# Convolution in token rows with broadcast taps, and weight splits and layer kernel moved into the attention

**Profile.** The page is one execution under the profiler, slowest core; times in us unless marked ns, Lnnn a source line. Parts: engine busy times, 40 slices in busy tenths (PEclk is TensorE's granted clock), DMA queues, the critical chain, the costliest instruction groups (busy, mean ns, idle before and its releaser), DMA issues.

```text
span 805.0 us, 14560 instructions
## 1 busy us (share of the span) xinstructions
PE 743.2 (92%) x4860; PEld 589.1 (73%) x4860; DVE 639.3 (79%) x1404; ACT 469.4 (58%) x917; POOL 365.2 (45%) x342
## 2 busy tenths in 40 slices
PE   4688888986698999999999999999999999999997
PEld 3466666774576878878877877877788878878885
DVE  4487777776787788889898988899687887978776
ACT  1465666565454566676666665675565656655553
POOL 4265765565868624697776456244022111202200
PEclk7699999999699999999999999999999999999998
DMA  6000000004010001010110101010100101011041
GB/s 184 1 1 2 2 2 2 2 2 158 4 52 2 16 39 53 1 53 0 53 44 9 53 0 54 1 55 0 53 24 31 53 1 54 0 53 52 0 129 29
DMA packets 15351, 26.63 MB, mean 33 GB/s; under 512 B 2368, under 2 KB 11584, under 8 KB 13120
## 3 DMA queue, kind: packets, MB, share of 16 engines
q1 hardware_dynamic: 15296, 25.91, 9.6%
HBM read 23.68 MB, written 2.23 MB: 32 GB/s over the span
## 4 chain that ended last, share of the span: by engine, by line
PE 73%; POOL 10%; DVE 9%; ACT 4%; issue 4%; DMA 0%; DVEq 0%; ACTq 0%; POOLq 0%
PE bank L637 59%; POOL PR L1347 3%; PE bank L518 2%; PE bank L476 2%; POOL ST L1352 1%; PE bank L449 1%; PE bank L442 1%; PE bank L668 1%; DVE hf L1220 1%; DVE hlo L1225 1%; DVE stats L1014 1%; POOL rows L1417 1%; POOL rstd L1341 1%; DVE xn L1023 1%; DVE og L1110 1%
## 5 line engine op out<-in xcount | busy, mean ns | idle before, releaser
L960 ACT ACTIVATE sa<-bank 128x512 f32<-128x512 f32 x256 | 152.4, 596 | 200.1 <-PE bank L637 196.2
L1220 DVE TENSOR_TENSOR hf<-bank,sa 128x512 f32<-128x512 f32 x256 | 176.2, 688 | 86.4 <-PE bank L637 65.5
L1225 DVE TENSOR_TENSOR hlo<-hf,hhi 128x512 fp32r<-128x512 f32 x256 | 182.4, 713 | 0.0
L933 ACT ACTIVATE hhi<-hf 128x512 fp32r<-128x512 f32 x256 | 159.8, 624 | 10.9 <-DVE hf L1220 10.4
L637 PE MATMUL bank<-xhi,W1hi 128*128 128x512 f32 x256 | 109.1, 426 | 5.1 <-POOL xlo L1484 3.4
L1347 POOL TENSOR_TENSOR PR<-PR,CAUS 128x512 f32<-128x512 f32 x64 | 83.8, 1330 | 48.3 <-ACT PR L830 48.2
L637 PE MATMUL bank<-xhi,W3hi 128*128 128x512 f32 x256 | 101.5, 396 | 0.5 <-DVE hf L1220 0.5
L637 PE MATMUL bank<-hhi,W2hi 128*128 128x512 f32 x256 | 100.9, 394 | 1.0 <-DVE hlo L1225 1.0
L637 PE MATMUL bank<-xhi,W1lo 128*128 128x512 f32 x256 | 101.3, 396 | 0.0
L637 PE MATMUL bank<-xhi,W3lo 128*128 128x512 f32 x256 | 101.3, 396 | 0.0
L637 PE MATMUL bank<-xlo,W3hi 128*128 128x512 f32 x256 | 101.0, 395 | 0.0
(11 more groups left out here) (144 smaller groups left out, 1306.0 us busy)
## 6 DMA issues: line engine op xcount, KB each, us to landing
GB<-gate_rows SPq DMA_DIRECT2D x16, 1024.0 KB, 4.7
X<-x SPq DMA_DIRECT2D x8, 256.0 KB, 4.6
ST<-w SPq DMA_DIRECT2D x2, 1024.0 KB, 6.8
out<-X SPq DMA_DIRECT2D x8, 256.0 KB, 6.6
RP<-rope SPq DMA_DIRECT2D x1, 1024.0 KB, 5.4
gate_rows<-GS SPq DMA_DIRECT2D x16, 8.0 KB, 1.3
Wqkg<-wqkg SPq DMA_DIRECT2D x1, 192.0 KB, 3.7
ID<-ident SPq DMA_DIRECT2D x1, 64.0 KB, 2.6
```

The lines of the kernel that those rows point to most:

```text
L933: nc.scalar.activation(hs[k % 4][0][:], hf[k % 2][:], ACT.Copy)\
L960: nc.scalar.activation(sa[k % 2][:], bank[k % 2][:], ACT.Silu)\
L1220: tt(hf[k % 2][:], bank[2 + k % 2][:], sa[k % 2][:], ALU.mult)\
L1225: tt(hs[k % 4][1][:], hf[k % 2][:], hs[k % 4][0][:].bitcast(F32), ALU.subtract)\
```

**Old kernel.**

| what | value |
|---|---|
| time, median of 3 runs | 809.35 us (807.51 to 810.37) |
| profiled execution, its own time and its span | 806.92 us, 805.0 us |
| busy of the span: TensorE, VectorE, ScalarE, GpSimd | 92%, 79%, 58%, 45% |
| granted TensorE clock, mean | 0.967 of full speed |
| attention, from 100 to 130 us: busy of 30 us, TensorE, VectorE, ScalarE, GpSimd | 25.23, 24.86, 17.42, 18.61 us |
| mixture, from 640 to 680 us: busy of 40 us, the same engines | 40.00, 31.45, 24.67, 7.05 us |
| TensorE's longest single waits after 60 us | 6.5 us at L518 for GpSimd's mask (L1347); 3.7 us for VectorE's og (L1111); 3.4 us at L637 for GpSimd's xlo (L1484) |
| xlo on GpSimd (L1484), mean of its 16 | 1.45 us |

**Reference program.**

```python
# L is 8 here: the convolution runs over the batch axis, the same taps for every token
def _L0_attn_b_ref(x, log_dt, log_A_real, A_imag, B, C, D):
    k = _ssm_kernel(log_dt, log_A_real, A_imag, B, C, L)        # (128 channels, 8 taps)
    u = jnp.transpose(x, (1, 2, 0))
    y = irfft(rfft(u, n=2 * L) * rfft(k, n=2 * L), n=2 * L)[..., :L]
    return jnp.transpose(y + u * D[None, :, None], (2, 0, 1))

x = x + attention(_layernorm(x), ...)     # rope, 16 heads with decay, group norm, gate, projection
x = x + ffn(_layernorm(x), ...)           # softmax router, top 2 of 4 experts, 128 -> 512 -> 128
x = x + _L0_attn_b_ref(_layernorm(x), ...)
x = x + ffn(_layernorm(x), ...)           # the same weights again
```

**Change tried.**

- The convolution works on token rows. The norm xns (two buffers) goes straight into `push`; the taps K go out to DRAM as `k_rows` and come back broadcast to all partitions as KB, so that each product is a tensor_tensor with a broadcast operand in place of a tensor_scalar. The transposes `turn` and `convolved` and ScalarE's copy `turned` are gone, and `s_residual` reads CV from SBUF.
- The weights come into a buffer RAW of their own, one after the other, at the start, and are split in twelve pieces, during attention steps 0 to 5: high on ScalarE, low on VectorE.
- The layer kernel is a generator, of which GpSimd takes up to four pieces in each attention step.
- In the attention the norm is applied on ScalarE with a scale and a bias (GpSimd makes the bias), `mix_v(n - 1, 3)` and `read_y` come earlier in their step, and the statistics of n+3 come ahead of the group statistics. `m_root(0)` comes after two masks of the last attention step instead of before it.

```diff
-        W1raw, W3raw = (ST[:, i * E * F:(i + 1) * E * F].rearrange("p (e f) -> p e f", e=E)
-                        for i in range(2))
-        W2raw = VE[0][:].rearrange("p c i h -> p (c i) h")
+        RAW = alloc(ctx, "RAW", [P, E, F])
...
+        KB = alloc(ctx, "KB", [P, B, C])
+        CV = alloc(ctx, "CV", [P, B, NC, C])
...
@@ sync @@
-            sp.wait_ge(made["sq"], NC * B)
-            sp.wait_ge(made["sk"], NC * B)
-            sp.dma_start(W1raw, w1.rearrange("e d f -> d e f")).then_inc(w_in[0], 16)
-            sp.dma_start(W3raw, w3.rearrange("e d f -> d e f")).then_inc(w_in[1], 16)
-            sp.wait_ge(pv_done, NC * (B - 1))
-            sp.dma_start(W2raw, w2.rearrange("e (m f) d -> f (e m) d", f=P)).then_inc(w_in[2], 16)
+            for i, src in enumerate(weights):
+                dst = RAW[:] if i < 2 else RAW[:].rearrange("p e (m d) -> p (e m) d", d=C)
+                if i:
+                    sp.wait_ge(w_lo[i - 1], E)
+                sp.dma_start(dst, src).then_inc(w_in[i], 16)
...
+            sp.wait_ge(k_ready, 1)
+            sp.dma_start(k_rows.rearrange("(d c) -> c d", c=C), K[:],
+                         allow_slow_non_contiguous=True).then_inc(k_out, 16)
+            sp.wait_ge(k_out, 16)
+            sp.dma_start(KB[:].rearrange("p d c -> p (d c)"), k_rows.partition_broadcast(P))\
+                .then_inc(k_in, 16)
...
@@ tensor @@
+                if behind:
+                    mix_v(n - 1, 3)
                 if far:
                     front_T(n + 2)
                 if ahead:
                     stack("sq", n + 1, 0)
-                if behind:
-                    mix_v(n - 1, 3)
...
-            def turn(b):
...
-                    mm = pe.transpose(bank[7][:, c * P:(c + 1) * P], xns[:, c, :], ID[:])
...
-            def convolved(b):
...
-                    mm = pe.transpose(bank[6][:, cs], CV[:, b, cs], ID[:])
...
-                mixture_step(n, p, tail_at(n - 1), front_at(n + 1), turn_at(n - 1))
+                mixture_step(n, p, tail_at(n - 1), front_at(n + 1))
...
@@ scalar @@
+            def high(i, e):
+                act.wait_ge(w_in[i], 16)
+                nc.scalar.activation(weight_part(i, 0, e), RAW[:, e, :], ACT.Copy).then_inc(w_hi[i], 1)
...
+                if n + 3 < B:
+                    a_apply(n + 3)
...
+                whole = n in (0, 2, 4)
+                step(n, {e: lambda e=e: high(n // 2, e) for e in range(E)} if whole else {})
...
@@ vector @@
                 if now:
                     mask(n, 0)
-                if behind:
-                    group_a(n - 1)
                 if farther:
                     a_stats(n + 3)
                 beside(0, extra)
+                if behind:
+                    group_a(n - 1)
...
+            def low_part(i, e):
+                dve.wait_ge(w_hi[i], e + 1)
+                tt(weight_part(i, 1, e), RAW[:, e, :], weight_part(i, 0, e).bitcast(F32),
+                   ALU.subtract).then_inc(w_lo[i], 1)
...
             def s_residual(b):
-                dve.wait_ge(s_y, b + 1)
-                add_to_x(b, bank[6], x3_done)
+                dve.wait_ge(cv_done, b + 1)
+                add_to_x(b, CV[:, b].rearrange("p c h -> p (c h)"), x3_done)
...
@@ gpsimd @@
             def layer_root(m):
-                inverse_root(a_ve, m, rstd[:], veps[:], NC, a_rs)
+                if m:
+                    pool.wait_ge(a_xn, m)
+                root_and_shift(a_ve, m, rstd[:], veps[:], mv[:, :, 0], 0, a_rs)
...
                # in step: one next(kernel) after mask(n, 1), one after mask(n, 2), two after mask(n, 3)
+                if now:
+                    next(kernel, None)
...
             def push(b, count, first_=0):
                 if first_ == 0:
-                    pool.wait_ge(s_xT, b + 1)
+                    pool.wait_ge(s_xn, b + 1)
+                    pool.wait_ge(k_in, 16)
...
-                    o, k = CV[:, b + d, :], K[:, d:d + 1]
+                    o, k = CV[:, b + d], KB[:, d:d + 1, :].to_broadcast([P, NC, C])
...
-                        own.link(ts(term[d % 2][:], x_, k, None, ALU.mult))
+                        own.link(tt(term[d % 2][:], x_, k, ALU.mult))
                         a = tt(o, o, term[d % 2][:], ALU.add)
...
-            m_root(0)
-            step(B - 1, {2: lambda: low_part(0, W1, W1raw), 3: lambda: (low_x(0, 0), exps(0))})
+            step(B - 1, {0: lambda: m_root(0), 3: lambda: (low_x(0, 0), exps(0))})
             m_root(1)
             group_root(B - 1)
-            terms = kernel_terms()
-            kernel_powers(*terms, lambda: (low_x(1, 1), exps(1)))
+            for _ in kernel:
+                pass
+            low_x(1, 1)
+            exps(1)
```

More of the change, by code:

```diff
@@ L139, in build @@
         bank = [ctx.enter_context(nc.psum_tensor(f"bank{i}", [P, 512], F32)) for i in range(8)]
+        k_rows = nc.dram_tensor("k_rows", (B * C,), F32, kind="Internal").ap()
         gate_rows = nc.dram_tensor("gate_rows", (2, P * NC * E), F32, kind="Internal").ap()
@@ L176, in build @@
         xs = [[alloc(ctx, f"x{s}0", [P, T], F32R) for s in ("hi", "lo")]]
-        GB = [alloc(ctx, "GB0", [P, E, T])]
+        W2 = [alloc(ctx, f"W2{s}", [P, NCH, C], F32R) for s in ("hi", "lo")]
+        RAW = alloc(ctx, "RAW", [P, E, F])
+        rows = alloc(ctx, "rows", [P, 56, NS])
+        BC4 = alloc(ctx, "BC4", [P, 4, NS])
+        DD = alloc(ctx, "DD", [P, 1])
+        DT = alloc(ctx, "DT", [P, 1])
+        L2 = alloc(ctx, "L2", [P, B, 2, NS])
+        tmp = alloc(ctx, "tmp", [P, B, 2, NS])
+        K = alloc(ctx, "K", [P, B])
         att = ExitStack()
@@ L205, in build @@
             gs6, gmv, gst, gsm = group[:, 0:6], group[:, 6:8], group[:, 8:10], group[:, 10:15]
-        W1raw, W3raw = (ST[:, i * E * F:(i + 1) * E * F].rearrange("p (e f) -> p e f", e=E)
-                        for i in range(2))
-        W2raw = VE[0][:].rearrange("p c i h -> p (c i) h")
-        W2 = [alloc(ctx, f"W2{s}", [P, NCH, C], F32R) for s in ("hi", "lo")]
+        GB = [alloc(ctx, "GB0", [P, E, T])]
         hs = [[alloc(ctx, f"h{s}{i}", [P, F], F32R) for s in ("hi", "lo")] for i in range(4)]
[L215 to L221, removed]
         xs.append([alloc(ctx, f"x{s}1", [P, T], F32R) for s in ("hi", "lo")])
@@ L227, in build @@
         GB.append(alloc(ctx, "GB1", [P, E, T]))
[L229 to L232, removed]
+        xns = [alloc(ctx, f"xns{i}", [P, NC, C]) for i in range(2)]
+        KB = alloc(ctx, "KB", [P, B, C])
+        CV = alloc(ctx, "CV", [P, B, NC, C])
+        term = [alloc(ctx, f"term{i}", [P, NC, C]) for i in range(2)]
         sst = alloc(ctx, "sst", [P, NC, 6])
@@ L262, in build @@
             sem("gm_ready"), sem("gv_ready"), sem("gr_ready"), sem("og_ready"), sem("x1_done"))
[L264 to L267, removed]
+        k_ready, k_out, k_in, cv_read, cv_done = (
+            sem("k_ready"), sem("k_out"), sem("k_in"), sem("cv_read"), sem("cv_done"))
+        s_ve, s_rs, s_xn = sem("s_variance"), sem("s_rstd"), sem("s_normed")
+        x3_done = sem("x3_done")
         stored = sem("stored")
@@ L355, in beside, with weight_part @@
                     part[k]()
+        def weight_part(i, part, e):
+            if i < 2:
+                return (W1, W3)[i][part][:, e, :]
+            return W2[part][:, FC * e:FC * (e + 1), :].rearrange("p m d -> p (m d)")
         def begun(i, n):
@@ L384, in _ @@
             sp.dma_start(LOWER[:], lower).then_inc(ffn_in, 16)
-            sp.wait_ge(made["sq"], NC * B)
-            sp.wait_ge(made["sk"], NC * B)
-            sp.dma_start(W1raw, w1.rearrange("e d f -> d e f")).then_inc(w_in[0], 16)
-            sp.dma_start(W3raw, w3.rearrange("e d f -> d e f")).then_inc(w_in[1], 16)
-            sp.wait_ge(pv_done, NC * (B - 1))
-            sp.dma_start(W2raw, w2.rearrange("e (m f) d -> f (e m) d", f=P)).then_inc(w_in[2], 16)
+            parts = ((DT[:], log_dt), (rows[:, 0], log_a), (rows[:, 1], a_im),
+                     (BC4[:, 0:2], bc), (BC4[:, 2:4], cc),
+                     (DD[:], dd.rearrange("(h o) -> h o", o=1)))
+            for dst, src in parts:
+                sp.dma_start(dst, src).then_inc(par_in, 16)
+            assert 16 * len(parts) == PARTS
+            weights = (w1.rearrange("e d f -> d e f"), w3.rearrange("e d f -> d e f"),
+                       w2.rearrange("e (m f) d -> f (e m) d", f=P))
+            for i, src in enumerate(weights):
[3 more added lines that the diff above has]
+                sp.dma_start(dst, src).then_inc(w_in[i], 16)
             def gates_out(g, p):
@@ L401, in gates_out @@
                              row.partition_broadcast(P)).then_inc(mix["gld"], 16)
[L403 to L413, removed]
-            gates_out(0, 0)
+            gates_out(0, 0)
+            sp.wait_ge(k_ready, 1)
[4 more added lines that the diff above has]
+                .then_inc(k_in, 16)
             gates_out(1, 1)
@@ L670, in tile_back @@
                 mm.then_inc(mix["ob"], 1)
-            def turn(b):
```

(132 more changed lines are left out.)

21 lines of the change are left out of this document (1 added, 20 removed).

**Predicted.** TensorE was taken to bound the kernel once the mixture steps run. From 809.35 us, gains of 9, 12 and 4 us, with no net change in the attention, gave 784 us, range 769 to 799.

**After the run.** Faster: a run takes 1.5% less time than it did.

The changed kernel takes 795.2 us (median, 794.41 to 795.93), beside 808.5 us for the kernel before on the same chip: a ratio of 0.985 (95% interval 0.983 to 0.988), 13 us less where 25 were forecast. That is less than the 2% that would count as faster, though 795.2 us lies inside the stated range. The profiled execution spans 794.1 us, against 805.0.

What follows compares the result with a forecast made beforehand.

Steps and rivals of the forecast that it cites:

- The convolution: Mixture steps 1 to 9: removing both kinds of transposes and the waits around them was counted as 9 us gained.
- The end of the attention: Where the attention ends: the new order on GpSimd and the early weight splits were to take away 12 us.
- Mixture step 0 and the first chunks of step 1: From xlo's end to chunk 5 of step 1: 7.5 us over the pace, of which 4 were counted as gained.
- The attention: Attention steps taking the layer kernel's pieces and twelve split pieces: no net change, give or take 8 us.

**Why the gain was half of the forecast.**

**The main cause.** The changed kernel gained 13 us (808.5 to 795.2) and not 25, mainly because the convolution in token rows, which was to give 9 us, gained nothing. Put back alone to channel rows with its transposes, it leaves the time at 795.7 us. What it gained on TensorE it lost on VectorE: its products on GpSimd are tensor_tensor with a broadcast operand instead of tensor_scalar, and while such a product runs, VectorE's subtractions and additions of two SBUF tiles take longer. With the products as tensor_scalar again, in the same places and still in token rows (each product then takes the tap of its partition, so the convolution's values are others and the amount of work is the same), VectorE's hlo, the subtraction that takes the low part of the hidden values, falls from a mean of 874 to 758 ns, mixture steps 3 to 6 from 148.5 to 141.2 us, and the time to 788.7 us, against 795.7 for the old convolution on the same chip. So the removal of the transposes is worth 7.0 us, near the forecast, and the tensor_tensor form takes all of it back. By step, against the old convolution: step 7, where most sums were turned back, falls from 39.7 to 35.2 us and step 9 from 37.2 to 35.7, and steps 3 to 6 rise from 142.1 to 148.5 us. The broadcast operand wasn't tried apart from the tensor_tensor form; that the form alone holds hlo up is seen below, in a tensor_tensor without a broadcast.

How it goes can be read in the two engines' timelines of the changed kernel (start us, us, instruction); VectorE:

```profile
349.58 1.52 DVE L1191 TENSOR_TENSOR hlo<-hf,hhi 128x512 fp32r<-128x512 f32 x1
351.02 0.68 DVE L1203 TENSOR_TENSOR otmp<-bank,GB 128x512 f32<-128x512 f32 x1
351.73 1.07 DVE L1206 TENSOR_TENSOR oacc<-oacc,otmp 128x512 f32<-128x512 f32 x1
```

and GpSimd at the same time:

```profile
349.26 1.29 POOL L1497 TENSOR_TENSOR term<-xns,KB 128x512 f32<-128x512 f32 x1
350.63 1.62 POOL L1498 TENSOR_TENSOR CV<-CV,term 128x512 f32<-128x512 f32 x1
```

hlo begins 0.3 us into GpSimd's product and ends 0.55 us after the product's end; alone it takes 0.68 us. GpSimd's next operation then takes 1.62 us where 1.29 is its undisturbed time. otmp, which reads PSUM and one SBUF tile, is untouched at 0.68. In the kernel before, VectorE:

```profile
345.72 0.68 DVE L1225 TENSOR_TENSOR hlo<-hf,hhi 128x512 fp32r<-128x512 f32 x1
...
347.14 1.42 DVE L1225 TENSOR_TENSOR hlo<-hf,hhi 128x512 fp32r<-128x512 f32 x1
...
349.30 0.68 DVE L1225 TENSOR_TENSOR hlo<-hf,hhi 128x512 fp32r<-128x512 f32 x1
```

and GpSimd:

```profile
344.63 2.00 POOL L1509 TENSOR_SCALAR term<-XT,K 128x512 f32<-128x512 f32 x1
346.71 1.29 POOL L1510 TENSOR_TENSOR CV<-CV,term 128x512 f32<-128x512 f32 x1
347.98 2.00 POOL L1509 TENSOR_SCALAR term<-XT,K 128x512 f32<-128x512 f32 x1
```

The hlo inside a tensor_scalar takes its 0.68 us, and GpSimd's product is stretched; the hlo that meets the tensor_tensor (here the addition into CV, without a broadcast) takes 1.42. In that trace 28 hlo begin inside a tensor_scalar product that is then added into CV; 27 of them take 0.67 or 0.68 us, and one, which begins 0.24 us into its product, takes 0.99. Beside the first batch's products, which go straight into CV one after the other, hlo takes 0.68 to 1.03 us. The change made all of GpSimd's convolution in these steps tensor_tensor, where before only the additions, somewhat under half of its instructions, were; and these are the steps where VectorE, with the second norm's statistics on it, had the least to spare.

Not every tensor_tensor on GpSimd does this. In the changed kernel the one for the router's exponentials, of 128x16, lets hlo pass in 0.68 us:

```profile
357.25 2.93 POOL L1510 TENSOR_TENSOR LE<-EULER,LD 128x16 f32<-128x16 f32 x1 [1.58 <-DVE LD L1150]
...
357.83 0.68 DVE L1191 TENSOR_TENSOR hlo<-hf,hhi 128x512 fp32r<-128x512 f32 x1
```

The Trainium skill has a rule for this, in "SBUF — State Buffer", section "Who interferes with whom": a VectorE instruction with two SBUF inputs contends with a GpSimd instruction that reads SBUF, and the contention is an exclusive lock. The trace agrees for GpSimd's tensor_tensor of 128x512 (hlo 1.42 and 1.52 us, otmp 0.68). It does not agree for the two others, which also read SBUF: inside the tensor_scalar hlo keeps 0.68 us in 27 of 28 cases and GpSimd is the slower, 2.00 us, and inside the tensor_tensor of 128x16 hlo keeps 0.68 us too.

**Point by point.**

- The convolution was to give 9 us, because TensorE loses its transposes. The failing step is the premise behind it, that TensorE bounds these steps with or without the change. In steps 3 to 6 VectorE came to bound them (148.5 us against 141.5). The measured term is 0, and 7 with the products as tensor_scalar. The forecast gave no cost to the new form of the products.
- The end of the attention was to give 12 us, by the root of the first mixture norm, which no longer precedes GpSimd's masks, and by the weight splits taken away. Right in kind, and 9.1 us in the trace. The root put back ahead of the masks costs 5 us (800.3 us). The weight splits put back cost about 4 (799.4 us): they take 6.0 us at the attention's end and 2.3 in mixture step 0, and their twelve pieces cost 4.8 us in the attention.
- Mixture step 0 and the first chunks of step 1 were to give 4 us, by the end of TensorE's 3.4 us wait for xlo, GpSimd's low part of step 1's input. The wait is gone, and from xlo's end in the attention to chunk 5 of step 1 it takes 47.0 us instead of 53.3, so 6.3. Step 0 alone gives 4.7 of it. The rest came with the clock: after the wait, TensorE's granted clock was 0.66 from 260.94 to 266 us in the kernel before, and in the changed kernel it is 1.00 through step 1.
- The attention was to come out even, within 8 us, and its steps 0 to 5 came out 4.3 us longer. With the layer kernel made at the end again, they take 130.1 us against 137.4 (and 133.1 before the change): the pieces cost about 7 us and the rest of the change saves about 3. So idle time took most of the pieces, which were counted as 33 us by their span, and not all: GpSimd's work in these steps is 116.5 us with them and 93.2 without, and its waits ahead of its masks are 18.3 us instead of 37.1. Beginning the pieces one step later changes nothing (797.0 us). How the 7 us reach TensorE isn't shown by a run; in these steps its wait for VectorE's rope products is 6.5 us with the pieces and 2.7 without, its wait for a mask only 0.8 with them.
- That 795.2 us lies inside the range of 769 to 799 is owed to the width of the range: of the four terms, 9, 12, 4 and 0, the first measured nothing, the second 9, the third 6, and the last a loss of 4.
- Of the 10.9 us between the spans, 1.1 are lost again after mixture step 9; see the last section.

**What to carry to other kernels.**

Before work is rewritten to relieve the busiest engine, look at how much the second one has left: here VectorE had 32 to 33 us of work in steps of 35, and 0.1 us on each of sixteen subtractions, with the routing's small operations, was enough to lose a gain of 7 us. On GpSimd, choose an operation by what it does to VectorE and not by its own duration: the tensor_scalar of 1.9 us was cheaper than the tensor_tensor of 1.6. An engine's idle gaps ahead of work that others wait for take extra work, but not for nothing: here 23 us of pieces on GpSimd made the stage about 7 us longer.

**What the runs showed of the hardware that was not expected.**

- GpSimd's tensor_tensor of 128x512 and VectorE's operations on two SBUF tiles hold each other up (0.68 to 1.52 us, 1.29 to 1.62), while GpSimd's tensor_scalar mostly slows only itself (1.56 to 2.00 us). Small operations on VectorE suffer most in proportion: the routing's comparison of 128x64 takes 894 ns on average in three steps after, and in three before:

```profile
L1178 DVE TENSOR_TENSOR GT<-LG 128x64 f32<-128x64 f32 x3 | 0.6, 207 | 0.0
```

- In the second mixture layer, which the change doesn't touch, the even steps take 35.00 us after the change and 34.48 before; the odd ones take 35.24 and 35.23. All seven kernels with the change or part of it show 35.00, the one with the old convolution too. Over the eight even steps of both layers this would be 4 us, an estimate. The cause wasn't tried and stays open; that it is the place of buffers and instructions is a guess.
- TensorE's clock at the attention's end: from the last step's first mask to the mixture, TensorE had 12.6 us of work in 21.1 before the change, at a mean granted clock of 0.67; after it, 11.8 in 15.7 at 0.89. So part of what shorter waits gave there came as time at 2.4 instead of 1.2 GHz.
